# A compact buffer for the third attention's values: 40 cleaning steps over 27 units, then a spread

## The diff under test

The value projections go from PSUM to `Vc`, a view of `ctx` (2048 columns: 16 batches of 128), in one copy of all partitions per batch. The bias is added there, and the cleaning runs there: 4 pieces of values instead of 9, so 40 steps in all instead of 65. Units of an even number take two steps and those of an odd number one, all behind `remainder`; the last step is in unit 26. In units 27 to 30, ScalarE spreads the cleaned values into the block diagonal of `vpair`, two copies a unit (64 partitions x 512 values each), and the expansion of the keys moves from units 9 to 16 to units 14 to 21. The first product of the attention's probabilities with the values waits for the eight copies instead of for the cleaning.

```diff
-PIECES = KEY_PIECES + -(-B * 272 // HALF)
+PIECES = KEY_PIECES + B * (D // 2) // HALF
...
+        Vc = ctx[:, :, :].rearrange("p t n -> p (t n)")
...
-                    o = Vp[r, :, j, h, 0:16]
+                    o = Vc[r, :].rearrange("p (b n) -> p b n", b=B)[:, :, 16 * j:16 * j + 16]
...
-                            pe.wait_ge(s_piece, PIECES * CLEAN)
+                            pe.wait_ge(a["v_ready"], 8)
...
-                for h in range(2):
-                    r = slice(h * S, (h + 1) * S)
-                    ins = copy(Vp[r, b, :, h, 0:16], ps[r, 4 + b % 4, 0:D // 2].rearrange("p (j e) -> p j e", e=16))
-                ins.then_inc(a["v_done"], 1)
+                copy(Vc[:, b * (D // 2):(b + 1) * (D // 2)], ps[:, 4 + b % 4, 0:D // 2]).then_inc(a["v_done"], 1)
...
+            def expand_values(k):
+
+                q, h = k // 2, k % 2
+                r, n = slice(h * S, (h + 1) * S), 4 * (D // 2)
+                act.wait_ge(s_piece, PIECES * CLEAN)
+                copy(Vp[r, 4 * q:4 * q + 4, :, h, 0:16],
+                     Vc[r, q * n:(q + 1) * n].rearrange("p (b j e) -> p b j e", b=4, e=16)).then_inc(a["v_ready"], 1)
...
-                if 9 <= n < 17:
-                    expand_keys(n - 9)
+                if 14 <= n < 22:
+                    expand_keys(n - 14)
+                if 27 <= n < 31:
+                    for k in range(2 * n - 54, 2 * n - 52):
+                        expand_values(k)
...
-                    ap = vpair[:, (piece - KEY_PIECES) * HALF:min((piece - KEY_PIECES + 1) * HALF, B * 272)]
+                    ap = Vc[:, (piece - KEY_PIECES) * HALF:(piece - KEY_PIECES + 1) * HALF]
...
-                if n < C1 and 3 * n + k < PIECES * CLEAN:
-                    clean_step(3 * n + k)
+                i = 3 * (n // 2) + 2 * (n % 2) + k
+                if n < C1 and k < 2 - n % 2 and i < PIECES * CLEAN:
+                    clean_step(i)
...
                                 ALU.mult).then_inc(f3["mid"], 1)
-                cleaning(n, 0)
                 v.wait_ge(f3["mid"], n + 1)
...
                                 ALU.mult).then_inc(f3["h"], 1)
+                remainder(3, n)
+                cleaning(n, 0)
                 cleaning(n, 1)
-                remainder(3, n)
-                cleaning(n, 2)
```

## The computation

```python
def _L2_xattn_ref(hidden_states, audio_tokens, attention_mask, Wq, bq, Wk, bk, Wv, bv, Wo, bo, ...):
    hs, at = _nan_clean(hidden_states), _nan_clean(audio_tokens)   # nan -> 0, limits +-1e4
    q = _nan_clean(proj(hs, Wq, bq, S))
    k = _nan_clean(proj(at, Wk, bk, T))
    v = _nan_clean(proj(at, Wv, bv, T))
    scores = jnp.clip(jnp.einsum('bhsd,bhtd->bhst', q, k) / scale, -50.0, 50.0)
    ...
    probs = jax.nn.softmax(scores, axis=-1)
    probs = probs / (probs.sum(axis=-1, keepdims=True) + 1e-08)
    ctx = jnp.einsum('bhst,bhtd->bhsd', probs, v)
    ...
def _L1_ffn_ref(x, ...):   # the layer before
    ...
    h = _silu_mul(x @ w_gu.T, I)
    acc + h @ w_d.T * cw[:, None]
```

## The kernel as it stood

| | before |
|---|---|
| median of 3 runs | 904.27 us (901.94 to 906.07) |
| profiled execution: time, span | 904.71 us, 902.4 us |
| TensorE busy | 768.7 us (85%) |
| VectorE busy | 602.8 us (67%) |
| ScalarE busy | 432.9 us (48%) |
| GpSimd busy | 334.8 us (37%) |
| mean granted TensorE clock | 0.894 |
| VectorE busy, 280 to 300 us | 19.28 of 20 us |
| TensorE busy, 280 to 300 us | 18.07 of 20 us |
| VectorE busy, 340 to 360 us | 11.23 of 20 us |
| TensorE busy, 340 to 360 us | 20.00 of 20 us |

### Its profile

One profiled execution on the slowest core, in us unless ns is written; L12 is line 12 of the kernel. 1 busy time (PEld: TensorE's weight loads), 2 busy tenths in 40 slices (PEclk: granted clock), 3 DMA queues, 4 the chain that ended last, 5 costly groups with the idle time before them and its releaser, 6 DMA issues.

```text
span 902.4 us, 15206 instructions
## 1 busy us (share of the span) xinstructions
PE 768.7 (85%) x5416; PEld 582.5 (65%) x5416; DVE 602.8 (67%) x1199; ACT 432.9 (48%) x824; POOL 334.8 (37%) x431
## 2 busy tenths in 40 slices
PE   5888769487879999989999889859773999899996
PEld 4666635355656778868777657648663995566764
DVE  4869432770899985785777765655686346388886
ACT  2443111237335544544555535514337423499995
POOL 5101420251785555643444542345420130033430
PEclk9969669679899999998999998869985559999999
DMA  9500000000344444442333410001000000011111
GB/s 364 188 1 1 1 0 1 1 0 30 117 126 135 147 146 149 145 144 88 118 118 117 110 36 24 25 12 48 24 1 1 5 13 13 1 35 36 36 34 47
DMA packets 24507, 59.51 MB, mean 66 GB/s; under 512 B 3364, under 2 KB 4540, under 8 KB 23836
## 3 DMA queue, kind: packets, MB, share of 16 engines
q1 hardware_dynamic: 24300, 57.61, 20.1%
q0 software_dynamic: 144, 1.05, 0.4%
HBM read 57.50 MB, written 1.15 MB: 65 GB/s over the span
## 4 chain that ended last, share of the span: by engine, by line
PE 39%; DVE 32%; ACT 15%; issue 9%; POOL 2%; DMA 1%; ACTq 1%; DVEq 0%; POOLq 0%
PE ps L570 36%; ACT kpair_r L1087 3%; DVE hid_h L1712 3%; ACT act_s L1383 3%; DVE x L1489 3%; ACT probs_r L1087 2%; DVE xn L1411 2%; DVE st L1492 2%; DVE hid_h_r L1593 2%; DVE mid_t L1705 1%; DVE cr L1583 1%; DVE cr L1585 1%; DVE vpair L1587 1%; DVE vpair L1460 1%; DVE early L1766 1%
## 5 line engine op out<-in xcount | busy, mean ns | idle before, releaser
L570 PE MATMUL ps<-qT_r,probs_r 128*128 128x512 f32 x768 | 233.5, 408 | 6.0 <-DVEq L1495 3.1
L570 PEld LDWEIGHTS ps<-qT_r,probs_r 128*128 128x128 f32 x768 | 145.6, 193 | 40.1 <-issue 5.7
L570 PE MATMUL ps<-probs_r 128*128 128x512 f32 x288 | 108.9, 419 | 23.0 <-DVE hid_h_r L1593 22.4
L431 POOL TENSOR_TENSOR probs_r<-wring,probs_r 128x512 fp32r<-128x512 f32 x72 | 102.3, 1421 | 56.7 <-ACT probs_r L1087 56.1
L1087 ACT ACTIVATE probs_r<-wring 128x512 fp32r<-128x512 f32 (+1 forms) x128 | 67.5, 529 | 53.7 <-PE ps L570 53.7
L570 PE MATMUL ps<-xn_r,probs_r 128*128 128x512 f32 x288 | 91.2, 398 | 0.0
L409 POOL TENSOR_SCALAR ve<-mv 128x1 f32<-128x1 f32 x64 | 16.0, 250 | 201.5 <-DVE mv L1493 197.3
L570 PEld LDWEIGHTS ps<-probs_r 128*128 128x128 f32 x288 | 56.0, 195 | 47.0 <-DVE hid_h_r L1593 35.4
L1593 DVE TENSOR_TENSOR hid_h_r<-hid_h,probs_r 128x512 fp32r<-128x512 f32 x72 | 55.2, 766 | 43.9 <-ACT probs_r L1087 43.9
L438 POOL TENSOR_TENSOR probs_r<-wring,probs_r 128x256 fp32r<-128x256 f32 x56 | 49.4, 883 | 82.5 <-ACT probs_r L1087 82.0
L1087 ACT ACTIVATE probs_r<-hid_h 128x512 fp32r<-128x512 f32 x72 | 45.2, 627 | 53.8 <-DVE hid_h L1712 51.8
(11 more groups left out here) (259 smaller groups left out, 1479.6 us busy)
## 6 DMA issues: line engine op xcount, KB each, us to landing
wring<-w_dram SPq DMA_DIRECT2D x56, 384.0 KB, 3.3
wring<-w_dram SPq DMA_DIRECT2D x32, 256.0 KB, 2.6
kpair<-gates_rows SPq DMA_DIRECT2D x28, 256.0 KB, 3.4
late<-late_dram SPq DMA_DIRECT2D x1, 5243.0 KB, 27.4
kpair<-gates_rows SPq DMA_DIRECT2D x8, 224.0 KB, 3.3
kpair<-gates_rows SPq DMA_DIRECT2D x8, 192.0 KB, 3.3
rows<-rows_dram SPq DMA_DIRECT2D x1, 1316.5 KB, 13.2
kpair<-gates_rows SPq DMA_DIRECT2D x8, 160.0 KB, 3.4
```

Of the source, the lines that this page charges most:

```text
L431: pool.tensor_tensor(WL[:, n % 2, 0:W2COLS], wring[:, n % 2, 0:W2COLS], WH[:, n % 2, 0:W2COLS], ALU.subtract).then_inc(Fs[l]["up_lo"], 1)
L570: return pe.matmul(o, lhsT, rhs, start=start, stop=stop, skip_group_check=True)
```

## Timing with the edit

The kernel now needs 0.8% less time.

| | before | after |
|---|---|---|
| median of 20 runs | 905.22 us (901.55 to 907.29) | 897.01 us (893.17 to 902.49) |
| ratio, 95% interval | | 0.992 (0.9904 to 0.9935) |
| profiled execution: time, span | 904.71 us, 902.4 us | 898.17 us, 896.3 us |
| TensorE busy | 768.7 us (85%) | 768.0 us (86%) |
| VectorE busy | 602.8 us (67%) | 586.6 us (65%) |

The kernel is faster by 0.8%, some 8 us, where 14 us were forecast. One execution of this study, of the kernel before without the bias additions, took 1440.94 us in a slow state; the ratios go by the other executions.

The account below looks back on a forecast made before the run. The prediction took ScalarE's value copies to bound the stretch ahead of unit 0 and VectorE the units with cleaning, then TensorE. Savings of 4.5 + 8 + 3 - 0.5 - 1 = 14 us gave 890 us, range 884 to 899 us.

Parts of the forecast that it names:

- VectorE sets the pace in the units with cleaning: Feed-forward units with cleaning: VectorE sets the pace, 5.5 us a unit from 0 to 8, 4.75 us from 8 to 13.
- about 4.2 us a unit remain: Units with cleaning after the change: 1.5 VectorE steps a unit instead of 3, practically TensorE's pace, say 4.2 us.
- units 0 to 5 are held up by the bias additions: Units 0 to 5: they stay held up by GpSimd's bias additions and save some 3 us.
- from unit 6 to unit 20 each unit saves 0.55 us: Units 6 to 20: 15 units save 0.55 us each, some 8 us.
- sixteen copies of ScalarE take half the time of 32: Value copies ahead of unit 0: 32 half-partition copies take 9.4 us, sixteen whole ones 4.7 us; 4.5 us saved.
- 21 to 26, lose 0.5 us: Units 21 to 26 lose 0.5 us in the forecast's sum.
- The slack: Units with steps: a matmul stage of slack absorbs the alternation of two steps and one.
- the spreading copies cost 1 us: Units 27 to 30: ScalarE's eight spreading copies may cost 1 us.
- The rival: Units 0 to 26: both steps collide with GpSimd, 4.9 us a unit, ending at 906 us; no chance of its own.

## Looking back

### Why the prediction was wrong, and what it had right

A unit is counted here from one remainder (VectorE's low part of `h`) to the next. The main cause of the gain is the smaller number of cleaning steps, 40 instead of 65: in units 9 to 19 VectorE, with three steps a unit, set a pace of 4.78 us, and with 1.5 steps a unit the pace is 4.20 us, which brings 6.3 us in the two profiles. The value copies, halved in number, bring another 2.6 us. The gain came out at 8 us (905.22 to 897.01 us, ratio 0.992) and not 14 us mainly because the saving was counted in full from unit 6 on, where units 6 to 8 lost time instead. In the profiles, the copies, the cleaning units and the spreading copies together bring 2.6 + 6.7 - 0.3 = 9.0 us. Two later stretches in which the granted clock differed took 2.8 us back there; how that part averages over many executions was not measured.

1. The forecast said that VectorE sets the pace in the units with cleaning, and that about 4.2 us a unit remain when the steps are halved. That is right for the units behind the bias additions: units 9 to 19 fell from 52.57 to 46.25 us, 4.20 us a unit. With the 40 steps put back into their old places, three a unit up to unit 13, units 9 to 19 took 47.66 us and the kernel 900.2 us, so the number alone brings 4.9 of these 6.3 us. With all 65 steps moved behind the remainder, and nothing else changed, the kernel took 918.06 us: the new places bring nothing by themselves. Whether they or the thinner spread bring the rest was not taken apart.

2. The forecast said that units 0 to 5 are held up by the bias additions but still save 3 us, and that from unit 6 to unit 20 each unit saves 0.55 us, some 8 us in all. The second half of this is the step that failed. Units 0 to 5 did save more than their share, 4.0 us (33.84 to 29.86 us). But units 6 to 20 saved 3.4 us only (70.81 to 67.44 us): units 6 to 8 lost 2.1 us (14.59 to 16.68 us), and unit 20 lost 0.9 us, where the kernel before had the short last piece of its cleaning, of 256 columns (3.65 to 4.51 us); only units 9 to 19 saved what was counted. The hold-up of the additions does not end with unit 5, because GpSimd works ahead: the additions of unit 5 stand before the low parts of the weights of units 7 and 8. After the change GpSimd is the pace: its round of two weight splits and three additions takes 5.7 us with no idle time, the chain that ended last holds nothing but its work from 228.72 to 264.14 us, and units 7 and 8, which have no additions, still take 5.67 and 5.07 us. Before the change the same chain lay on VectorE there (237.88 to 262 us), busy for 20.00 of the 20 us from 240 to 260 us with operations lengthened beside GpSimd's. Its rounds took 5.75 us, and GpSimd's now take nearly as long. So units 0 to 8 together went from 48.43 to 46.54 us, 1.9 us, where the forecast's figures make 4.65 us. With the additions left out, the kernel after took 38.48 us for these units and 885.25 us in all, and the kernel before 42.66 us: without them the change would have brought 4.2 us there, close to what had been counted on.

3. The forecast said that sixteen copies of ScalarE take half the time of 32 and save 4.5 us. The copies did keep their length, 0.28 us for 64 partitions and for 128. But one copy a batch is shorter than the batch's products: 128 matmuls take 7.27 us, 0.45 us a batch, and they become the pace, a term that the sum left out. The stretch fell from 10.21 to 7.63 us only: 2.6 us, 1.9 us less than forecast. With half-partition copies put back it took 10.00 us, and the kernel 899.41 us. The Trainium skill, "ScalarE: Activation LUTs", section "What ACT_TABLE_LOAD costs", gives an activation of 128 partitions with immediate scale and bias as 186 ns and 0.833 ns a column, which is an estimate of 293 ns for 128 columns. The trace has 277 ns for such a copy, 5% less, and 279 ns for a copy of 64 partitions.

4. The forecast said that the units that now have steps and had none, 21 to 26, lose 0.5 us. They lost 0.9 us (24.56 to 25.48 us). A unit with two steps takes 4.5 to 5.1 us and one with a single step 3.4 to 3.8 us, and a pair of them 8.3 to 8.7 us, where two units without steps take 8.2 us. The slack did not quite absorb the alternation.

5. The forecast said that the spreading copies cost 1 us. They cost 0.3 us from the remainder of unit 28 to that of unit 31 (14.12 to 14.43 us).

6. The rival, both steps colliding with GpSimd for 4.9 us a unit in all 27 units, did not come about. In units 14 and 15 the first step after the remainder starts just ahead of GpSimd's weight split and takes 0.42 us; the second one of unit 14 waits and takes 1.74 us. The 906 us of this rival don't follow from its figures either: 27 units at 4.9 us are 132.3 us, 3.1 us above the 129.2 us that they took before, and with 4.5 us saved on the copies and 1 us lost on the spreading it would have ended near 904 us.

What the profiles add beyond this is the clock. Two stretches that the change doesn't touch differ between the kernels: unit 36 took 10.11 us in the profile after and 8.75 to 8.86 us in all the others, and units 58 to 63 (in the next feed-forward layer) took 72.38 us before, 73.79 us after and 69.93 us without the additions. The first is not a property of the change, since the kernel with half-partition copies, the same in that stretch, took 8.84 us. For the second the cause of the differences was not isolated; it is no property of the additions, since the kernel before with all steps behind the remainder, which has the additions, took 69.96 us.

### What to carry to other kernels

Before work is taken off the engine that sets the pace, count for each stretch what a round of every other engine takes without idle time. Here GpSimd's round took 5.7 us in the first units, and VectorE needed 4.74 us a unit with three steps when GpSimd's bias additions were left out, so less work on VectorE brought little there. Work that is queued ahead of another unit's inputs holds up that unit too, so carry the hold-up past the last unit that has such work. Steps that fill an engine's wait for another one are cheap where they stand; to move them behind the last operation of a unit pays only if the engine then fits under the next pace with that wait left open.

### What the runs showed of the hardware

VectorE's operations that start beside a running GpSimd operation end shortly after it. Before the change, a step of one SBUF input took 0.42 us alone and 1.53 us beside GpSimd's weight split, which it outlasted by 0.28 us (it ran from 288.68 to 290.21 us, the split from 288.31 to 289.93 us); in the kernel after, the step of two SBUF inputs that started at 296.46 us ended at 298.20 us, 0.54 us after GpSimd's split (296.35 to 297.66 us). `mid`, which reads PSUM and one SBUF input, took 0.67 to 0.69 us wherever GpSimd stood. By the Trainium skill, "SBUF — State Buffer", section "Who interferes with whom", VectorE and GpSimd share a pair of ports under an exclusive lock, for VectorE's two-port modes and its operations with two SBUF inputs; the traces agree. GpSimd pays as well: a bias addition of the kernel after takes 0.73 us at the least and 1.07 us in the median of the 16.

Copies of ScalarE that take half the partitions in turn don't overlap in these traces. Out of PSUM, 64x128 copies of 0.28 us came every 0.295 us. Two spreading copies of 64 partitions and 512 columns took 1.31 us, where one takes 0.64 us, and two copies of 128 partitions and 512 columns right behind them 1.09 us, where one takes 0.60 us. ScalarE's timeline of the kernel after:

```profile
355.08 1.31 ACT L1088 ACTIVATE vpair<-ctx 64x512 f32<-64x512 f32 x2
356.42 1.09 ACT L1088 ACTIVATE qT<-ps 128x512 f32<-128x512 f32 x2
```

The first pair reads SBUF and the second PSUM, but that is not the difference: two copies of 128x512 out of SBUF, at 354.02 and 354.56 us in the same timeline, overlap by 0.09 us. Why those of half the partitions don't was not taken apart.

TensorE's granted clock behind unit 58, in windows of 5 us that begin 4 to 5 us after its remainder (columns: span, busy time and count of TensorE, its weight loads, VectorE, ScalarE and GpSimd, then the clock and DMA). Before:

```profile
540.00:545.00 5.00, 5.00 (x40) 3.81 (x40) 1.90 (x4) 3.24 (x4) 0.64 (x1) 0.50 0.01 3
545.00:550.00 5.00, 5.00 (x20) 4.07 (x19) 1.12 (x2) 2.73 (x5) 1.23 (x1) 0.78 0.00 0
```

After:

```profile
533.00:538.00 5.00, 5.00 (x40) 3.80 (x40) 1.97 (x4) 3.24 (x4) 0.43 (x1) 0.50 0.02 5
538.00:543.00 5.00, 5.00 (x19) 3.96 (x17) 1.12 (x3) 1.91 (x4) 0.94 (x2) 0.65 0.00 0
```

And after, without the bias additions:

```profile
521.00:526.00 5.00, 4.60 (x46) 3.21 (x45) 1.31 (x4) 3.34 (x5) 0.64 (x1) 0.88 0.01 3
526.00:531.00 5.00, 4.93 (x38) 3.93 (x38) 3.21 (x9) 3.17 (x5) 1.29 (x1) 1.00 0.18 52
```

A granted clock of 0.50 is 1.2 GHz, 1.00 is 2.4 GHz. The program is the same there in all three, but the clock comes back to 1.00 at another point of it, and with that go 1.4 us one way (73.79 against 72.38 us for units 58 to 63) and 2.5 us the other (69.93 us): as much as several of the terms that the prediction weighed.
